# A macaron block on eight cores: a few operations reordered, and six more products of ones on TensorE

## The edit

On TensorE four products of ones are added before the first transpose; after the sum of |W1| six become five, and two more follow once `below` is done; one more is added before the output projection. On VectorE `mix_split_lo(1)` moves ahead of `norm_shift(2)` and `mix_stats(3)`, the variances for the layer norm move behind `norm_shift(3)`, and `sum_y(2)` moves ahead of `gate_y(3)`. On GpSimd the lower half of q moves behind `mix_root(3)` and the wait for the second shift; `z_root(2)` moves ahead of `add_y(0)`, and `add_y(1)` waits for the third block's normalisation. Of the eight DMAs that place q, SyncE issues five instead of four and ScalarE three instead of four.

```diff
@@ block.sync
             for q in range(QUADS):
                 place_q(sp, 0, q)
+            place_q(sp, 1, QUADS - 1)
@@ block.tensor
             pe.matmul(ps_poles, quad_of[:], lp_quads[:], start=True, stop=True).then_inc(poles_spread, 1)
+            keep_warm(ps_x2, 4)
             pe.wait_ge(ident_ready, 1)
             ffn_transpose(0)
             keep_warm(ps_x2, 4)
             pe.wait_ge(abs_summed, 1)
             pe.matmul(ps_abs[0], ones_f[:], absum[:, 0:1], start=True, stop=True).then_inc(abs_total, 1)
-            keep_warm(ps_x2, 6)
+            keep_warm(ps_x2, 5)
+            pe.wait_ge(below_done, 1)
+            keep_warm(ps_x2, 2)
             pe.wait_ge(w1_ready, 1)
...
             pe.wait_ge(mlp_w_ready, 1)
-            keep_warm(ps_warm, 4)
+            keep_warm(ps_warm, 5)
@@ block.scalar
-                if i < NB - 1:
-                    place_q(act, 1, 2 * i - 2)
-                    place_q(act, 1, 2 * i - 1)
+                if i == 1:
+                    place_q(act, 1, 0)
+                if i == 2:
+                    place_q(act, 1, 1)
+                    place_q(act, 1, 2)
@@ block.vector
             ffn_residual(3)
+            mix_split_lo(1)
             norm_shift(2)
             mix_stats(3)
-            dve.tensor_scalar(var_ln[:], mv[:, MIX, :, 1], LN_EPS, None, ALU.add).then_inc(ln_var, 1)
-            mix_split_lo(1)
             gate_xv(0)
             norm_shift(3)
+            dve.tensor_scalar(var_ln[:], mv[:, MIX, :, 1], LN_EPS, None, ALU.add).then_inc(ln_var, 1)
             mix_split_lo(2)
...
             z_norm(0)
+            sum_y(2)
             gate_y(3)
-            sum_y(2)
             z_split_lo(0)
@@ block.gpsimd
             mix_root(2)
+            mix_root(3)
+            pool.wait_ge(shift_ready, 2)
             pool.wait_ge(q_hi, 1)
             pool.tensor_tensor(q_parts[:, :, :, 1], q_all[:, :, :], q_parts[:, :, :, 0], ALU.subtract).then_inc(q_ready, 1)
-            mix_root(3)
-            pool.wait_ge(shift_ready, 2)
...
             z_root(0)
             z_root(1)
+            z_root(2)
             add_y(0)
+            pool.wait_ge(z_normed, 2 + T4)
             add_y(1)
-            z_root(2)
             add_y(2)
```

## The computation

```python
x = x + 0.5 * ffn(layernorm(x), W1, b1, W2, b2)       # W1, W2 ternary: clip(round(w / mean|w|))
x = x + mixer(layernorm(x), ...)
x = x + 0.5 * ffn(layernorm(x), W1, b1, W2, b2)

def mixer(u, ...):
    z = rmsnorm(u, pre_norm_w) @ in_proj_w.T           # 384 channels
    x2, x1, v = split(short_conv(z, 3 taps) + short_b)
    h = sum_s residues * exp(log_poles * t)            # impulse response, 16 states a channel
    xv = x1 * v
    y = (causal_conv(xv, h) + xv * D_skip) * x2
    y = y @ out_proj_w.T + u
    zm = rmsnorm(y, post_norm_w)
    return y + gelu(zm @ l1_w.T) * (zm @ l2_w.T) @ l3_w.T
```

## The kernel as it stood

| | us |
|---|---|
| time, median of 3 runs | 82.87 (82.68 to 83.69) |
| the profiled execution's own time | 82.55 |
| its span, slowest core (core 0) | 80.8 |
| spans of cores 0 to 7 | 80.8, 80.6, 78.9, 78.6, 78.6, 78.8, 78.2, 79.4 |
| busy on core 0: TensorE, VectorE, ScalarE, GpSimd | 68.5, 64.1, 51.6, 40.7 |
| the chain that ended last, share: TensorE, VectorE, DMA, GpSimd, ScalarE | 46%, 26%, 7%, 5%, 5% |

### One profiled run, no edit

How to read it: one execution, slowest core, us unless ns; L and a number is a source line. 1 busy time by engine, 2 the same in 40 slices (tenths; PEclk the granted TensorE clock), 3 DMA queues, 4 the chain that set the end, 5 groups by cost and what they waited for, 6 DMA issues and landing times.

```text
span 80.8 us, 2106 instructions; the slowest of 8 cores (78.2 to 80.8 us)
## 1 busy us (share of the span) xinstructions
PE 68.5 (85%) x763; PEld 57.5 (71%) x763; DVE 64.1 (79%) x206; ACT 51.6 (64%) x134; POOL 40.7 (50%) x64
## 2 busy tenths in 40 slices
PE   3957779999999946997899869599989999979960
PEld 2506466899899626886898746399979998759950
DVE  4853998978899795975999589887998988996750
ACT  3987828677999637558959215448242798947700
POOL 5980433956499566979400030951530308794800
PEclk9999999999999999999999999999999999999999
DMA  0799970027100000499100000000000000002121
GB/s 21 139 130 269 409 278 16 0 33 91 16 1 0 17 3 4 73 155 144 22 8 0 8 0 4 0 0 0 0 8 4 0 0 0 0 0 73 65 74 56
DMA packets 12678, 4.29 MB, mean 53 GB/s; under 512 B 10998, under 2 KB 11896, under 8 KB 12668
## 3 DMA queue, kind: packets, MB, share of 16 engines
q1 hardware_dynamic: 11572, 4.02, 22.2%
q10 hardware_dynamic: 1096, 0.14, 1.2%
HBM read 3.07 MB, written 0.56 MB: 45 GB/s over the span
## 4 chain that ended last, share of the span: by engine, by line
PE 46%; DVE 26%; DMA 7%; POOL 5%; ACT 5%; issue 5%; SPq 2%; DVEq 0%; ACTq 0%; POOLq 0%
DMA xres<-x 7%; PE bank L386 5%; PE bank L337 4%; PE bank L576 4%; DVE bn L826 3%; PE banks L514 3%; PE banks L358 3%; POOL r_z L1203 3%; PE banks L359 3%; PE bank L503 3%; PE bank L416 2%; DVE xn L848 2%; DVE h_lo L874 2%; DVE mv L832 2%; PE banks L528 2%
## 5 line engine op out<-in xcount | busy, mean ns | idle before, releaser
L1203 POOL TENSOR_TENSOR rstd<-var,mhalf 128x2 f32<-128x2 f32 x12 | 9.0, 748 | 15.1 <-DVE var L839 12.3
L386 PE MATMUL bank<-w_wide,h 128*128 128x128 f32 x68 | 11.0, 287 | 0.0
L651 ACT ACTIVATE h<-banks,small_in 128x256 f32<-128x256 f32 x19 | 7.9, 484 | 2.9 <-PE banks L359 2.9
L1203 POOL TENSOR_TENSOR r_z<-z_ss,mhalf 128x2 f32<-128x2 f32 x4 | 2.9, 714 | 12.9 <-DVE sq L1096 8.3
L386 PEld LDWEIGHTS bank<-w_wide,h 128*128 128x128 f32 x68 | 9.0, 194 | 0.1
L786 ACT ACTIVATE g<-bank 112x256 f32<-112x256 f32 x12 | 4.6, 383 | 6.2 <-PE bank L564 5.5
L358 PE MATMUL banks<-xnT_hi,w 128*128 128x256 f16 x24 | 7.1, 322 | 1.2 <-DVE w L903 1.0
L452 PE MATMUL bank<-ones_h 128*128 128x256 f16 x32 | 6.9, 368 | 1.3 <-DVE ones_h L965 1.3
L826 DVE BATCH_NORM_STATS2 bn<-xres 128x6 f32<-128x128 f32 x24 | 5.8, 281 | 1.7 <-DMA xres<-x 1.6
L359 PE MATMUL banks<-xnT_lo,w 128*128 128x256 f16 x24 | 7.1, 322 | 0.0
L562 PE MATMUL bank<-zT_hi,l_hi 128*112 128x256 f16 x24 | 6.6, 275 | 0.0
(11 more groups left out here) (171 smaller groups left out, 220.2 us busy)
## 6 DMA issues: line engine op xcount, KB each, us to landing
mlpw<-mlp_w SPq DMA_DIRECT2D x1, 592.0 KB, 8.3
mixw<-mix_w SPq DMA_DIRECT2D x1, 576.0 KB, 6.9
t_mat<-impulse_dram SPq DMA_DIRECT2D x4, 128.0 KB, 4.8
out<-xres SPq DMA_DIRECT2D x3, 128.0 KB, 1.9
xres<-x SPq DMA_DIRECT2D x2, 128.0 KB, 4.3
w_raw<-w1t SPq DMA_DIRECT2D x1, 256.0 KB, 3.7
w_raw<-w2t SPq DMA_DIRECT2D x1, 256.0 KB, 5.8
res_rows<-residue_rows SPq DMA_DIRECT2D x1, 256.0 KB, 6.0
```

The source lines that it names most:

```text
L386: pe.matmul(o, h32[:, n % 2, f, cut], w2_wide[:, f - 1 if f else 0, :], start=False, stop=False)
L651: act.activation(h32[:, n % 2, f, :], ps, ACT.Gelu, bias=bias).then_inc(gelu_done, 1)
L1203: return pool.tensor_tensor(dst[:, at], src[:, at], mhalf[:, at], ALU.pow)
```

## Measured

The edit saved 3.7% of the run time.

| | before | after |
|---|---|---|
| time, median of 4 executions each | 82.78 us (82.68 to 83.69) | 80.75 us (79.70 to 81.55) |
| profiled execution: its own time, span of its slowest core | 82.55, 80.8 us | 81.44, 79.6 us |
| busy on the slowest core: TensorE, VectorE, ScalarE, GpSimd | 68.5, 64.1, 51.6, 40.7 us | 70.8, 62.5, 51.3, 41.0 us |

The medians differ by 2.03 us. The ratio of the times is 0.963, with a 95% interval of 0.950 to 0.975.

What follows compares the result with a forecast made beforehand. The kernel was taken as a chain through all engines: a gain counts only where it shortens a wait that ended last, on the slowest core. 82.9 - 1.3 - 0.8 - 0.5 = 80.3 us, range 78.8 to 82.0 us.

Steps and rivals of the forecast that it cites:

- The start: Before the first up-projection: products of ones fill TensorE's idle time and raise its clock earlier on core 0, 1.3 us.
- the 2 us: At the start: up to 2 us come off the slowest core if core 0's clock rises as on core 4.
- The mixer: TensorE's 1.84 us wait for a lower half mostly goes by the moved split, less some given back: 0.8 us.
- the give-back: In the mixer: GpSimd's row of work and the placing of q, both later, return some gain; no separate size.
- The gate stage: Second normalisation takes 1.33 us beside two additions; delaying an addition gives about 0.5 us.
- The strongest way to no gain: One core's clock still rises late and the read-out waits for q's placing: under 1 us gained, 82.2 us.

## Looking back

### Why the prediction was right, and where it was wrong

The prediction was 80.3 us, in the range 78.8 to 82.0 us; measured were 80.75 us, from 82.78 us. The direction and the size came out. The gain was summed from three terms: 1.3 us at the start, 0.8 us in the mixer, 0.5 us in the gate stage. That the sum came within half a microsecond is in part luck: the largest term, half of the 2.6 us, was worth nothing, and the other two brought about 1.9 us instead of 1.3 us.

The main cause of the measured outcome is two sets of moves: each ends a collision of GpSimd with VectorE, and the first also takes work out from behind one. In the mixer, the second block's lower half is made ahead of the shift and the statistics, and GpSimd's lower half of q goes behind its last root (the shift took 1.22 us beside that operation, and 0.16 us without it). In the gate stage, GpSimd's first addition goes behind the third root and its second behind the third normalisation. The kernel before with these two sets alone took 80.69 us against 82.55 us, 1.86 of the 2.03 us that the whole change gained.

**The start: this step failed.** The prediction said that products of ones in TensorE's idle time ahead of the first up-projection would bring forward the rise of its clock on the slowest core, for 1.3 us. With the products alone the kernel took 83.07 us against 82.58 us, and the whole change without them took 80.71 us. The idle time did shrink. On core 0 it was 0.98 us before and 0.17 us after. The rise did not come earlier. In the kernel after, core 4 was still at the lower level 4.5 us after its first up-projection (a product of 256 columns takes 0.42 us there, against 0.27 us at the upper level), while core 7 was at the upper one within half a microsecond. TensorE's timeline, first on core 4, then on core 7:

```profile
10.81 0.40 PE L359 MATMUL banks<-xnT_hi,w 128*128 128x256 f16 x1 [0.18 <-DVE w L909]
...
15.37 0.42 PE L360 MATMUL banks<-xnT_lo,w 128*128 128x256 f16 x1
```

```profile
9.76 0.39 PE L359 MATMUL banks<-xnT_hi,w 128*128 128x256 f16 x1
...
10.16 0.28 PE L359 MATMUL banks<-xnT_hi,w 128*128 128x256 f16 x1
```

From the first up-projection to the mixer's first product with a lower half, the eight cores need 14.4 to 15.4 us before (mean 14.9) and 14.4 to 15.5 us after (mean 14.8). So the spread is as before, and it is 1 us, not 2. The page "TensorE: Matmul & The Clock Gate" of the Trainium skill, in its Part 1, says that the number of slow products at the start of one and the same kernel differs from run to run; these cores agree.

The comparison that the 2 us came from was also misread. Core 4 of the kernel before ended 2.2 us earlier than core 0, and the prediction laid that on the clock. By stages only 0.7 us of it lie between the first up-projection and the mixer's first lower half (14.75 against 15.44 us). Another 0.85 us lie ahead of the first up-projection (9.75 against 10.60 us), and 0.5 us in the last stage (12.4 against 12.9 us). The part ahead is read as an input that came later: on core 0 VectorE waited 1.37 us for it and started the second statistics at 7.81 us, on core 4 at 6.24 us without a wait. The weights that the first up-projection waits for are made behind it in VectorE's list. VectorE's timelines, core 0 and then core 4 of the kernel before, at the same operation:

```profile
7.81 0.48 DVE L826 BATCH_NORM_STATS2 bn<-xres 128x6 f32<-128x128 f32 x2 [1.37 <-DMA xres<-x]
```

```profile
6.24 0.49 DVE L826 BATCH_NORM_STATS2 bn<-xres 128x6 f32<-128x128 f32 x2
```

**The mixer: right, and a little larger.** The prediction said that TensorE's wait of 1.84 us for a lower half would mostly go, less what the later q gives back, for 0.8 us. The time from the mixer's first product with a lower half to the first state product fell from 12.6 to 11.0 us, and the read-out gave 0.7 us back, 0.9 us net; with the mixer's moves alone the kernel took 81.44 us against 82.58 us, 1.1 us. Which of the mixer's moves brings how much was not tried. Of the two things named for the give-back, GpSimd's later work and the later placing of q, the first was right. GpSimd's work now meets VectorE's: a copy takes 0.74 us instead of 0.38 us and two taps 1.94 us instead of 1.53 us, and the scan waits behind them. With GpSimd's subtraction of 1.46 us, the lower half of the gated weights, left out of the whole change the read-out started 3.0 us after the Toeplitz products again, not 3.7 us. The placing of q by DMA was as late in that kernel as in the kernel after, so it is not what held the read-out; the chain of waits goes through the scan.

**The gate stage: right in kind, mis-sized, and with a loss that was not foreseen.** The prediction put 0.5 us on an addition that no longer runs beside the second normalisation. With GpSimd's two moves alone that normalisation went from 1.33 to 0.48 us, the time from the first product of the gated MLP to its first down-projection (the gated stage) from 5.6 to 4.75 us, and the kernel's time from 82.62 to 81.66 us. GpSimd's additions beside the normalisation on core 0 of the kernel before, then the normalisation and the first addition on core 0 with the two moves alone:

```profile
51.06 1.31 POOL L1315 TENSOR_TENSOR xres<-xres,y_sb 128x256 f32<-128x256 f32 x2
```

```profile
50.36 0.48 DVE L1105 TENSOR_SCALAR zm<-y_sb,r_z 128x128 f32<-128x128 f32 x2 [0.35 <-POOL r_z L1203]
...
51.82 0.69 POOL L1315 TENSOR_TENSOR xres<-xres,y_sb 128x256 f32<-128x256 f32 x1
```

The page "SBUF — State Buffer" of the Trainium skill, in its section on the two separate sides, says that GpSimd and VectorE, for VectorE operations of certain forms, share a pair of ports by an exclusive lock, held for a whole instruction. Here the 1.33 us beside two additions of 1.31 us together, and the 0.48 us without them, agree with that.

The move on VectorE of the third block's sum ahead of the fourth gating shortens the gated stage to 4.5 us on a core at full clock, of which the stage ahead takes about half back. It also lets TensorE idle by another 0.33 us just ahead of the gated MLP. In four kernels with this move 51 of 176 cores (each execution counted by itself) had a mean granted clock under 0.99: 8 of 32, 25 of 80, 6 of 32 and 12 of 32. Taking the move out of the whole change left 1 of 32, and taking it out of the change without the products of ones left none of 32. In the profiles of the four kernels 14 of the 15 such cores have the stretch at 1.2 GHz in the gated stage; on the last it begins ahead of that stage, at about 43 us. The stretch makes the gated stage 5.5 to 5.8 us, longer than 4.5 us by 1.0 to 1.3 us, and the slowest core often has it. So with all the gate stage's moves alone the kernel took 82.68 us against 82.58 us. That the move brings the stretch is shown; that the added idle time is the reason is not, as the kernel before idles almost as much there (1.21 us in all against 1.30 us). Why a given core has the stretch and its neighbour with the same idle times has not, no run tells.

The strongest way to no gain was a late rise plus a wait for the placing of q, at 82.2 us. The late rise did happen, on core 4 of the kernel after for one, but it happened before the change as well and so cost nothing against it.

### What to carry to other kernels

Where the time is that of the slowest of several cores, compare the cores stage by stage before giving their difference to one cause, and look at what a move does to the granted clock of each: here one that won at most 0.2 us on most cores put one core in four at half clock for a stretch, and cost as much as the gate stage's other moves had gained.

GpSimd's elementwise work beside VectorE's was paid for mostly by VectorE here (a normalisation of 1.33 us instead of 0.48 us, a copy of 0.74 us instead of 0.38 us). When such an operation is moved off the critical wait, see what its whole queue now runs beside.

Moves that gain alone are worth trying without their companions: here two of the four ideas in the change carried 1.86 of its 2.03 us.

### What the runs showed of the hardware

The clock of TensorE fell to the 1.2 GHz level with no long pause before it. On core 3 of the kernel after, the idle times ahead of the fall were 0.81, 0.16 and 0.33 us, with float32 products between them, and the granted clock was 0.50 for the whole of 50 to 52 us. In the kernel before, with 0.24, 0.81 and 0.16 us, none of the eight profiled cores fell there.

The other place for such a fall was the mixer: on one profiled core of the kernel before and on one of the kernel with GpSimd's moves in the gate stage alone, at about 30 us, behind the wait of 1.8 us, and the way to the state products took 14.2 us instead of 12.6 us. In the three kernels measured with the mixer's moves and without the third sum's, 1 of 96 cores was at a lower clock; in all runs of the kernel before beside the experiments, 20 of 264.

The granted clock of the profile does not show the slow start. On core 0 of the kernel before it reads 1.00 in every window of 2 us from 8 to 16 us, while products of 256 columns take 0.42 us up to the one that starts at 15.16 us. There the durations have to be read: at the upper level the same products take 0.27 us.
